# A modulated retention and MLP block: contiguous rows in DRAM, halves of the first unit's h, two ways to make its columns, and new orders

## What was changed

DRAM tensors are laid out so that each partition's part is contiguous (`x`, `out`, `wmod` by part, `w_qkvg` cut into `w_qk` and `w_vg`). The scale columns of the first layer norm (CA) are made on TensorE once that part of `wmod` has landed. The first batch's shift columns are made on VectorE (a product of a transposed copy of that part with silu(c) spread over partitions, and a sum along rows). The columns of SA, SB and CB come in one later go on TensorE. Unit 0's `h`, `hlo` and `qk` go half by half. All engines get new orders; only their beginnings are shown.

```diff
 "PE":
-  "0:cols 0:ht 0:fill.12 0:qk 0:vg 0:rows 0:qkt 0:cols.1 0:vg.1 0:sc 0:st 1:ht 0:o 0:o.1 1:qk 1:vg 0:yt "
-  "0:st.1 1:vg.1 0:had 0:proj 2:ht 1:qkt 1:st 0:had.1 0:had.2 0:had.3 2:qk 0:h2t 2:vg 1:sc 0:up 2:st 2:qkt "
+  "0:cols 0:ht 0:fill.2 0:fill.13 0:qk 0:vg 0:qkt 0:vg.1 0:cols.1 1:ht 0:rows 0:sc 1:vg 0:st 0:o 0:o.1 1:qk "
+  "1:vg.1 0:had 0:had.1 0:yt 0:st.1 2:ht 0:had.2 0:proj 1:qkt 2:vg 2:qk 1:st 0:had.3 0:h2t 2:vg.1 1:sc "
...
 "DVE":
-  "0:stats 0:norm 0:cols 0:wqk 1:stats 0:hlo 1:norm 0:rope 0:qb 0:w13 0:cols.1 0:sc 0:sc.1 0:rows 0:st "
-  "2:stats 0:ss 1:hlo 0:ss.1 0:wo 0:y 0:y.1 1:rope 0:ytlo 0:st.1 2:norm 0:w13.1 0:w2 0:proj 2:hlo 0:w2.1 "
+  "0:stats 0:norm 0:mul 0:sum 0:cols 0:wqk 0:hlo 1:stats 0:rope 0:qb 1:norm 1:hlo 2:stats 0:sc 0:sc.1 "
+  "0:cols.1 0:st 3:stats 4:stats 0:ss 0:ss.1 0:rows 0:wo 2:norm 0:y 0:y.1 1:rope 0:st.1 0:ytlo 0:w2 0:w13 "
...
 "ACT":
-  "0:wqk 0:h 0:wvg 0:vg 0:rows 0:w13 0:qb 0:qkt 0:wo 0:vg.1 0:kspl 1:h 0:ss 0:ss.1 1:vg 0:yt 1:vg.1 0:w2 "
+  "0:wqk 0:h 0:wvg 0:vg 0:qb 0:kspl 0:vg.1 0:w13 0:qkt 1:h 0:rows 0:w13.1 0:wo 0:ss 0:w13.2 0:ss.1 1:vg "
...
 "POOL":
-  "0:stats 1:stats 0:wvg 0:rope 0:w2r 0:w2r.1 0:ss 0:ss.1 0:w2r.2 2:stats 1:rope 0:w2r.3 0:proj 2:rope "
+  "0:stats 0:wvg 1:stats 0:rope 0:w2r 0:w2r.1 2:stats 0:w2r.2 0:ss 0:ss.1 0:w2r.3 1:rope 0:proj 2:rope "
...
 # SyncE: loads
-  sp.dma_start(xres[:, u], x[u // 2, u % 2 * UT:(u % 2 + 1) * UT].rearrange("(t p) d -> p t d", p=P)
-               ).then_inc(in_x0[u].sem, 16)
+  sp.dma_start(xres[:, u], x[:, u]).then_inc(in_x0[u].sem, 16)
+  sp.dma_start(c_row[:], c_0.to_broadcast([P, D])).then_inc(in_crow.sem, 16)
   sp.dma_start(c_sb[:], c_t).then_inc(in_c.sem, 16)
   load_x(0)
-  for i in range(2):
-      sp.dma_start(wmod_sb[:, :, i * D:(i + 1) * D], wmod[:, :, i * D:(i + 1) * D]).then_inc(in_mod1[i].sem, 16)
+  sp.dma_start(wmod_sb[:, CA], wmod[:, CA]).then_inc(in_ca.sem, 16)
+  sp.dma_start(wmod_t[:], wmod_cols).then_inc(in_wt.sem, 16)
+  sp.dma_start(raw_qk[:], w_qk).then_inc(in_wqk.sem, 16)
   sp.dma_start(ident[:], ident_in).then_inc(in_id.sem, 16)
-  sp.dma_start(raw_qkvg[:, :, 0:QK], w_qkvg[:, :, 0:QK]).then_inc(in_wqk.sem, 16)
-  sp.dma_start(raw_qkvg[:, :, QK:QK + VG], w_qkvg[:, :, QK:QK + VG]).then_inc(in_wvg.sem, 16)
+  sp.dma_start(raw_vg[:], w_vg).then_inc(in_wvg.sem, 16)
...
-  sp.dma_start(wmod_sb[:, :, 2 * D:6 * D], wmod[:, :, 2 * D:6 * D]).then_inc(in_mod2.sem, 16)
+  sp.dma_start(wmod_sb[:, SA:], wmod[:, SA:]).then_inc(in_mod.sem, 16)
...
-  sp.dma_start(xres[:, 2:UNITS], x[1:B].rearrange("b (t p) d -> p (b t) d", p=P)).then_inc(in_xr.sem, 16)
+  sp.dma_start(xres[:, 2:UNITS], x[:, 2:UNITS]).then_inc(in_xr.sem, 16)
...
 # TensorE
+  def columns(ps, parts, done):
+      for n, (part, h) in enumerate(itertools.product(parts, range(KC))):
+          for kc in range(KC):
+              mm = pe.matmul(ps[:, n * B:(n + 1) * B], wmod_sb[:, part, kc, h * P:(h + 1) * P], sc_sb[:, kc, :],
+                             start=(kc == 0), stop=(kc == KC - 1))
+      mm.then_inc(done.sem, 1)
+  elif kind == "cols" and k == 0:
+      pe.wait_ge(a_sc.sem, 1)
+      pe.wait_ge(in_ca.sem, 16)
+      columns(pu1, (CA,), t_ca)
+  elif kind == "cols":
+      pe.wait_ge(in_mod.sem, 16)
+      pe.wait_ge(d_ca.sem, 1)
+      columns(pu1, (SA, SB, CB), t_cols)
...
+  if u == 0:                                             # in "qk"
+      for kc in range(KC):
+          pe.wait_ge(d_h0lo.sem, kc + 1)
+          for j in range(2):
+              of = slice(j * P, (j + 1) * P)
+              mm = three(pb[:, j * QK:(j + 1) * QK], [((h1_hi[:, kc, of], h1_lo[:, kc, of]),
+                                                       (wqk_hi[:, kc], wqk_lo[:, kc]))],
+                         start=(kc == 0 and j == 0), stop=(kc == KC - 1))
+      mm.then_inc(t_qk.sem, 1)
+      return
...
 # VectorE
+  elif kind == "mul":
+      dve.wait_ge(a_crow.sem, 1)
+      dve.wait_ge(in_wt.sem, 16)
+      dve.tensor_tensor(prod[:], wmod_t[:], c_row[:].unsqueeze(1).to_broadcast([P, KC, D]), ALU.mult
+                        ).then_inc(d_prod.sem, 1)
+  elif kind == "sum":
+      dve.wait_ge(d_prod.sem, 1)
+      dve.reduce_sum(mod_cols[:, 0, 0], prod[:], AX.X).then_inc(d_shift.sem, 1)
+  elif kind == "hlo" and u == 0:
+      for kc in range(KC):
+          dve.wait_ge(a_h0.sem, kc + 1)
+          split(d_h0lo, h1_lo[:, kc], h32a[:, kc], h1_hi[:, kc])
...
 # ScalarE
+  act.wait_ge(in_crow.sem, 16)
+  act.activation(c_row[:], c_row[:], ACT.Silu).then_inc(a_crow.sem, 1)
   act.wait_ge(in_c.sem, 16)
   act.activation(sc_sb[:], c_sb[:], ACT.Silu).then_inc(a_sc.sem, 1)
+  elif kind == "h" and u == 0:
+      act.wait_ge(t_ht.sem, 1)
+      act.wait_ge(d_shift.sem, 1)
+      act.wait_ge(d_ca.sem, 1)
+      for kc in range(KC):
+          act.activation(h32a[:, kc], pa[:, kc * UT:(kc + 1) * UT], ACT.Identity, bias=mod_cols[:, 0, 0, kc:kc + 1],
+                         scale=mod_cols[:, 0, 1, kc:kc + 1]).then_inc(a_h0x.sem, 1)
+          act.wait_ge(a_h0x.sem, kc + 1)
+          act.activation(h1_hi[:, kc], h32a[:, kc], ACT.Copy).then_inc(a_h0.sem, 1)
```

More of the change, by code:

```diff
@@ L1 @@
+import itertools
 from contextlib import ExitStack
@@ L30 @@
 MIN_GATE = 0.25
-SA, CA, GA, SB, CB, GB = range(6)
+CA, SA, GA, SB, CB, GB = range(6)
 F32 = mybir.dt.float32
@@ L55 @@
     "SP": steps(
-        "0:rows 0:rows.1 0:rows.2 0:rows.3 1:qb 2:qb 3:qb 4:qb 5:qb 6:qb 0:out 7:qb 1:out 2:out 3:out 4:out 5:out "
+        "0:rows 0:rows.1 0:rows.2 0:rows.3 1:qb 2:qb 3:qb 4:qb 5:qb 0:out 6:qb 1:out 2:out 3:out 7:qb 4:out 5:out "
         "6:out 7:out"),
     "PE": steps(
[11 rows of a table removed]
-    "DVE": steps(
[15 rows of a table removed]
-    "ACT": steps(
[11 rows of a table removed]
-    "POOL": steps(
[7 rows of a table removed]
[11 rows of a table added]
+    "DVE": steps(
[15 rows of a table added]
+    "ACT": steps(
[11 rows of a table added]
+    "POOL": steps(
[7 rows of a table added]
 }
@@ L117, in after, with adaln_block_kernel @@
         return (u - self.first) * self.per + k + 1
-def adaln_block_kernel(nc, x, c_t, w_qkvg, w_o, gnorm, w13, w2, wmod, ident_in, consts, trig, gate_dram, out):
+def adaln_block_kernel(nc, x, c_t, c_0, w_qk, w_vg, w_o, gnorm, w13, w2, wmod, wmod_cols, ident_in, consts, trig, gate_dram, out):
     with ExitStack() as ctx:
@@ L147, in adaln_block_kernel @@
         ss, vo, rso = (sb(n, [P, UNITS, 2, HEADS]) for n in ("ss", "vo", "rso"))
-        wqkvg_hi = sb("wqkvg_hi", [P, KC, QK + VG], F32R)
+        wqk_hi, wvg_hi = sb("wqk_hi", [P, KC, QK], F32R), sb("wvg_hi", [P, KC, VG], F32R)
         with ExitStack() as scope:
-            raw_qkvg = sb("raw_qkvg", [P, KC, QK + VG], scope=scope)
-        wqkvg_lo = sb("wqkvg_lo", [P, KC, QK + VG], F32R)
+            raw_qk, raw_vg = sb("raw_qk", [P, KC, QK], scope=scope), sb("raw_vg", [P, KC, VG], scope=scope)
+        wqk_lo, wvg_lo = sb("wqk_lo", [P, KC, QK], F32R), sb("wvg_lo", [P, KC, VG], F32R)
         wo_hi = sb("wo_hi", [P, KC, D], F32R)
@@ L180, in adaln_block_kernel @@
         qb = sb("qb", [P, 2, 2, 2, P], F32R)
+        with ExitStack() as scope:
+            wmod_t, prod = sb("wmod_t", [P, KC, D], scope=scope), sb("prod", [P, KC, D], scope=scope)
+            c_row = sb("c_row", [P, D], scope=scope)
         p32 = sb("p32", [P, 2, HEADS, P])
@@ L193, in adaln_block_kernel @@
         with ExitStack() as scope:
-            wmod_sb = sb("wmod_sb", [P, KC, 6 * D], scope=scope)
+            wmod_sb = sb("wmod_sb", [P, 6, KC, D], scope=scope)
         y_hi, y_lo = sb("y_hi", [P, KC, UT], F32R), sb("y_lo", [P, KC, UT], F32R)
@@ L209, in adaln_block_kernel @@
         in_x0 = [sem(f"in_x{u}") for u in range(2)]
-        in_xr, in_c, in_id, in_cst, in_mod2, in_wqk, in_wvg, in_wo, in_w2, in_gn = (
-            sem("in_" + n) for n in "xr c id cst mod2 wqk wvg wo w2 gn".split())
-        in_mod1 = [sem(f"in_mod1_{i}") for i in range(2)]
+        in_xr, in_c, in_crow, in_id, in_cst, in_wt, in_ca, in_mod, in_wqk, in_wvg, in_wo, in_w2, in_gn = (
+            sem("in_" + n) for n in "xr c crow id cst wt ca mod wqk wvg wo w2 gn".split())
+        a_crow, d_prod, d_shift, t_ca, d_ca = (sem(n) for n in "a_crow d_prod d_shift t_ca d_ca".split())
         in_trig = [sem(f"in_trig{i}") for i in range(2)]
@@ L222, in adaln_block_kernel @@
         t_cols, t_rows, t_had = (sem(n) for n in "t_cols t_rows t_had".split())
-        d_st1, d_mv1, p_ve1, p_rs1, d_xn1, t_ht, a_h32, a_h1, d_h1lo = (
-            sem(n) for n in "d_st1 d_mv1 p_ve1 p_rs1 d_xn1 t_ht a_h32 a_h1 d_h1lo".split())
+        d_st1, d_mv1, p_ve1, p_rs1, d_xn1, t_ht = (
+            sem(n) for n in "d_st1 d_mv1 p_ve1 p_rs1 d_xn1 t_ht".split())
+        a_h32, a_h1, d_h1lo = (sem(n, 1, 1) for n in "a_h32 a_h1 d_h1lo".split())
+        a_h0x, a_h0, d_h0lo = (sem(n) for n in "a_h0x a_h0 d_h0lo".split())
         t_qk, d_rope, p_rope, t_qkt, a_qkt, a_k = (sem(n) for n in "t_qk d_rope p_rope t_qkt a_qkt a_k".split())
@@ L345, in step @@
```

(99 more changed lines are left out.)

## What the kernel has to compute

```python
x = L0_attn_x                                            # 4 x 512 x 256
mod = (silu(c) @ wmod).reshape(4, 6, 1, -1)              # c 4 x 256, wmod 256 x 1536
sa, ca, ga, sb, cb, gb = (mod[:, i] for i in range(6))   # shift, scale, gate, twice
ga, gb = sign(ga) * max(|ga|, 0.25), sign(gb) * max(|gb|, 0.25)
h = layernorm(x) * (1 + ca) + sa
x = x + ga * retention(h)     # q, k, v, g products, rotary, 4 heads, decay, state, norm, * silu(g), Wo
h = layernorm(x) * (1 + cb) + sb
hid = silu(h @ W1.T) * (h @ W3.T)                        # 1024 wide
x = x + gb * (fwht(hid) @ W2.T)                          # Walsh-Hadamard transform, scaled
```

## Baseline

| | |
|---|---|
| median of 3 runs | 272.59 us (271.57 to 273.45) |
| profiled execution, its time and its span | 272.81 us, span 270.7 us |
| TensorE matmul busy | 254.2 us, 94% |
| VectorE, GpSimd, ScalarE busy | 63%, 51%, 42% |
| mean granted TensorE clock | 0.974 |
| DMA | 13.77 MB in 11,614 packets, 9,924 of them listed under 2 KB |

### Its profile

The page is one execution under the profiler, slowest core; times in us unless marked ns, Lnnn a source line. Parts: engine busy times, 40 slices in busy tenths (PEclk is TensorE's granted clock), DMA queues, the critical chain, the costliest instruction groups (busy, mean ns, idle before and its releaser), DMA issues.

```text
span 270.7 us, 5044 instructions
## 1 busy us (share of the span) xinstructions
PE 254.2 (94%) x1928; PEld 238.4 (88%) x1928; DVE 170.4 (63%) x342; ACT 114.5 (42%) x233; POOL 137.1 (51%) x158
## 2 busy tenths in 40 slices
PE   6689499799999899999999999999999999999995
PEld 6667486599989898999999899999999999998994
DVE  3366569897867766659574775555676647673322
ACT  2406226644446344546165506435335255224230
POOL 2079685444323733958145826632288536633432
PEclk9779869999999999999999999999999999999999
DMA  5999130000010001001000100003000410000102
GB/s 169 340 392 367 26 137 1 22 1 1 2 39 2 0 2 40 2 0 39 4 0 2 29 12 0 0 4 78 2 0 4 136 58 2 0 2 0 41 0 77
DMA packets 11614, 13.77 MB, mean 51 GB/s; under 512 B 1476, under 2 KB 9924, under 8 KB 11336
## 3 DMA queue, kind: packets, MB, share of 16 engines
q1 hardware_dynamic: 11592, 13.47, 15.4%
HBM read 9.65 MB, written 2.11 MB: 43 GB/s over the span
## 4 chain that ended last, share of the span: by engine, by line
PE 64%; DVE 11%; POOL 10%; DMA 6%; issue 3%; ACT 3%; SPq 2%; ACTq 0%; DVEq 0%
PE pu L369 24%; PE pacc L369 12%; PE pa L369 7%; PE pheads L369 6%; PE pb L369 3%; POOL rso L922 3%; PE pheads L376 3%; DMA xres<-x 2%; DMA gate_dram<-xn 2%; DVE yo L718 2%; POOL yo L968 2%; PE pheads L481 2%; PE pheads L520 2%; DVE xn L610 1%; POOL hid_lo L976 1%
## 5 line engine op out<-in xcount | busy, mean ns | idle before, releaser
L369 PE MATMUL pu<-h_hi,w_hi 128*128 128x256 f32 x256 | 73.4, 287 | 0.6 <-DVE h_lo L591 0.5
L369 PE MATMUL pu<-h_lo,w_hi 128*128 128x256 f32 x256 | 72.4, 283 | 0.0
L369 PE MATMUL pu<-h_hi,w_lo 128*128 128x256 f32 x256 | 72.4, 283 | 0.0
L976 POOL TENSOR_TENSOR hid_lo<-hid,hid_hi 128x512 fp32r<-128x512 f32 x31 | 41.5, 1344 | 41.0 <-ACT hid_hi L909 40.9
L369 PEld LDWEIGHTS pu<-h_hi,w_hi 128*128 128x128 f32 x256 | 49.0, 191 | 1.5 <-DVE h_lo L591 0.9
L369 PEld LDWEIGHTS pu<-h_lo,w_hi 128*128 128x128 f32 x256 | 49.0, 191 | 0.0
L369 PEld LDWEIGHTS pu<-h_hi,w_lo 128*128 128x128 f32 x256 | 49.0, 191 | 0.0
L904 ACT ACTIVATE silu<-pu 128x512 f32<-128x512 f32 x32 | 19.0, 594 | 45.3 <-PE pu L369 45.3
L757 DVE TENSOR_TENSOR hid<-silu,pu 128x512 f32<-128x512 f32 x32 | 21.8, 681 | 24.9 <-PE pu L369 15.5
L369 PE MATMUL pacc<-w_hi,hid_hi 128*128 128x256 f32 x120 | 35.4, 295 | 0.1
L369 PE MATMUL pacc<-w_hi,hid_lo 128*128 128x256 f32 x120 | 33.9, 283 | 0.0
(11 more groups left out here) (147 smaller groups left out, 604.5 us busy)
## 6 DMA issues: line engine op xcount, KB each, us to landing
raw<-w SPq DMA_DIRECT2D x4, 512.0 KB, 10.3
out<-xres SPq DMA_DIRECT2D x7, 256.0 KB, 2.4
xres<-x SPq DMA_DIRECT2D x1, 1536.0 KB, 14.5
qb<-qkt SPq DMA_DIRECT2D x24, 64.0 KB, 2.0
raw_w<-w SPq DMA_DIRECT2D x1, 1024.0 KB, 8.8
wmod_sb<-wmod SPq DMA_DIRECT2D x1, 1024.0 KB, 10.6
gates<-gate_dram SPq DMA_DIRECT2D x1, 1024.0 KB
xres<-x SPq DMA_DIRECT2D x2, 256.0 KB, 4.7
```

The lines of the kernel that those rows point to most:

```text
L369: mm = pe.matmul(ps, a, c, start=start and n == 0, stop=stop and n == len(ops) - 1, skip_group_check=True)
L976: pool.tensor_tensor(hid_lo[:, k % 2], hid32[:, k % 2], hid_hi[:, k % 2].bitcast(F32), ALU.subtract).then_inc(p_hid.sem, 1)
```

## Timing with the edit

Faster: a run takes 3.6% less time than it did.

| | before | after |
|---|---|---|
| median | 272.08 us (271.45 to 273.45, 4 runs) | 262.27 us (261.58 to 263.66, 4 runs) |
| ratio, 95% interval | | 0.9639 [0.9582, 0.9697] |
| span of the profiled execution | 270.7 us | 260.4 us |
| TensorE matmul busy | 254.2 us, 94% | 250.8 us, 96% |
| mean granted TensorE clock | 0.974 | 0.991 |

A forecast was written before the change was run, and what follows sets the result against it. The head's waits for loads and misplaced work were taken as the only source of gain: 2.5 + 0.5 + 3.3 + 1.0 = 7.3 us, against costs of 1.0 and about 1.3, net about 5. Forecast 267.6 us, range 263.5 to 272.0.

The forecast's parts named there:

- a gain can only come from the head: Whole kernel: only the first unit's attention, waiting for loads and for work queued in the wrong place, leaves time to gain.
- if the new orders of the middle are neutral: Middle of the kernel: condition on the net gain of about 5 us; the new orders there get no term.
- the state copy: VectorE, head: queued behind the gate rows, it kept TensorE waiting 3.3 us; going first, it was to save 3.3 us.
- the first h_lo: VectorE, first unit: made at 13.23 us behind the second unit's statistics; put first, 2.5 us come off.
- the split of the v and gate weights: GpSimd, head: 2.36 us long, moved ahead of the statistics, so the next product follows 2.5 to 3 us earlier.
- from about 40 us on TensorE is never long idle: TensorE after the head: the premise for looking for a gain only in the head.
- 1.0 for the clock: TensorE around the head's gaps: running at 0.72 and 0.77 of its clock costs about 2.5 us, 1.0 counted as gain.
- halves: First unit's h: taking it in halves gives perhaps another 0.5 us.
- The two passes for the shift columns: Product and sum, head: about 0.7 us each, mostly filling time in which the columns wait for their weights.
- The price of more bytes ahead of the other columns: Loads in the head: 0.38 MB more ahead of the other columns costs 1.0 us at 399 GB/s.
- y behind the gate rows: Head, first y: it still waits behind the gate rows, which do not come earlier; costs about 1.3 us.
- the way in which the kernel could have ended slower: Late gate store behind larger loads, VectorE stuck before y, later gaps: about 275.5 us; slower by over 1% given 0.12.

## Afterwards

### Why the prediction was wrong

The forecast was 267.6 us; 262.27 us were measured, below the range of 263.5 to 272.0. The main cause of the gain is the new orders of the engines: put on the old code with nothing else changed, they took the kernel from 272.03 to 259.92 us. Their traces are 12.4 us apart, and this divides into 6.7 us less idle time of TensorE in the first 55 us (10.54 to 3.84), 2.4 us less between 55 and 245 us (2.62 to 0.26), and 3.3 us less busy time, about 2 of it by estimate because less of the work ran at a lower clock. The rest of the change without the orders brought 0.8 us (271.27 us), and together with them costs about 2.35 us.

- **All orders but a few moves in the head were put at nothing ("a gain can only come from the head", "if the new orders of the middle are neutral"): this step failed.** The forecast priced the state copy, the first h_lo and the split of the v and gate weights, and set the rest to zero. These moves alone, in the old orders, bring 3.3 us (268.75 us); all new orders bring 12.1 us, so 8.8 us had no term. By the traces most of this lies in the head itself: TensorE's idle time in the first 55 us is 10.06 us with these moves and 3.84 us with all orders. Gone are, among others, the waits of 2.3 us for the weights of the gate rows, of 1.1 and 1.2 us for the h_lo of the next two units, and of 0.6 to 0.7 us for the first y and for a normalised unit. The middle was not neutral either: idle time between 55 and 245 us falls from 2.62 to 0.26 us. By the medians the middle's part is larger: with the new orders kept only up to the first up product the kernel took 265.28 us, which puts about 3.5 us of the 8.8 in the head and up to 5.4 behind it. How the 8.8 us divide is not settled to better than about 2 us, since that run has a seam between two orders and its profiled execution was an untypical one. Nor is it settled which engine's order brings how much. The premise that "from about 40 us on TensorE is never long idle" was true and no argument: a busy share of 94% left 16.5 us of idle time in all, much of it in short waits.
- **The state copy behind the gate rows (3.3 us, plus 1.0 for the clock, less 1.3 because y waits behind the rows): right in sum by luck, 3.35 us measured with that move alone.** The parts were not as thought. From the first product to the end, that move took only 0.4 us off TensorE's idle time, but 2.8 us off its busy time: the one long wait, behind which the clock stood at 0.50 for 6.5 us, became several short ones that add up to nearly as much, and the work after it ran at the full clock. Two errors cancel: idle time, less the price for y, was put at 2.0 us and came to 0.4, the clock at 1.0 and came to 2.8.
- **The first h_lo ahead of the second unit's statistics, and halves (3.0 us): wrong.** Moving h_lo and the weight split ahead brought nothing beside the state copy (268.75 against 268.68 us). TensorE began the first product 1.3 us sooner (11.60 instead of 12.92 us) and then waited 2.3 us for the weights of the gate rows. The new TensorE order, which takes the gate rows' product after the second `vg` and the next unit's transpose, has no such wait. In the changed kernel the first half of h_lo is done at 12.33 us, but TensorE is at its filling products until the first product at 13.58, since the transposes in front of them are late with x. The halves were not run alone. The two passes for the shift columns took 0.68 and 0.69 us, as forecast.
- **The price of more bytes ahead of the other columns (1.0 us): wrong place.** The later columns did not wait; x did, by about 2.5 us, most of it behind the spread row of c that is loaded first. With that row behind x the kernel took 261.29 us, 1.0 us less; that this equals the forecast's figure is luck.
- **y behind the gate rows (1.3 us): not paid in the changed kernel.** No row of the trace gave this price. With the state copy moved alone, TensorE did wait 1.65 us for y. In the changed kernel the gate rows' product comes so late that its store finds the loads nearly done: 1.4 us from issue to the next step (27.64 to 29.07 us) instead of 6.5, and TensorE has other work, the next unit's products, while y is made. So the way in which the kernel could have ended slower, a gate store that lands late, did not come about either.

### What to carry to other kernels

Where each engine runs a fixed list, look at which steps stand behind a step that waits for a load or a round trip through DRAM, and count the short waits of the bound engine too: each is small, but a new order can fill nearly all of them at once (2.62 us to 0.26 us here). A move that frees one engine early is worth only what the next load, or the next step on the other engines, lets through, so price moves together by running the orders alone on the old code, not as a sum of single terms. A long wait that is split into shorter ones can pay through the clock even when the idle time hardly falls: here 2.8 us against 0.4.

### What the runs showed of the hardware

- The clock fell to half behind waits of 3.31 us (0.50 from 31.5 to 38 us in the kernel before) and 2.57 us (0.55 from 28.2 to 32 us in the run with the new orders only up to the first up product). It did not fall behind one of 1.65 us with the state copy moved alone (1.00 between 26 and 36 us), nor behind one of 2.28 us with h_lo and the weight split moved too (1.00 between 18 and 26 us). It also fell without a wait: 0.50 from 24 to 26 us in the changed kernel. So these runs give no rule by the length of the wait alone. In the first case 6.43 us of work at half clock cost, by an estimate of half that time, 3.2 us on top of the wait of 3.3 us.
- The kernels in which the 128 rows of 1 KB of the last store lie 16 KB apart in DRAM ended 3.2 to 3.6 us after the last write (three kernels), those in which the rows lie side by side 2.3 us after it (five).
- Longer rows in the load of x did not bring x earlier: behind the same small load, VectorE read it from 4.52 us with rows of 2 KB and from 3.89 us with rows of 1 KB.
